# Row filling moved to the last batch of the front phases, and both second-layer phases written batch-ahead

## The chip, the cores and the metric

The kernel is one program on one core of a Trainium2 chip. The metric is the device time of the whole program in microseconds (us). TensorE (PE), VectorE (DVE), ScalarE (ACT), GpSimd (POOL) and SyncE (SP) each run their own instruction stream and meet at semaphores; 16 DMA engines move data, started from the SP, ACT and POOL queues.

## What is computed

Four layers act on x of shape (4, 96, 64, 64), each with a residual. The reference, cut to what the change touches (layer 1, the second convolution layer):

```
x = x + L1(_gn(x))                        # _gn: group norm over 3 channels x 64 x 64
x_dwt  = conv(pad(xn, 2, reflect), dec_filters 6x6, stride 2)      # 4 bands of 32 x 32 per channel
x_ll   = layernorm over channels(x_dwt[:, :, 0]); x_high = the other 3 bands
xz     = x_ll @ in_proj.T -> xc, z ; xc = silu(depthwise 3x3(xc) + b)
x_dbl  = x_proj of xc in 4 scan orders -> dt, B, C  (rows 6, 16, 16)
y      = sum over the 4 orders of the selective scan ; y = layernorm(y) * silu(z)
x_ll   = y @ out_proj.T
attn   = sigmoid(relu(mean(x_high) @ se_w1.T + b1) @ se_w2.T + b2)
out    = transposed conv(cat(x_ll, x_high * attn), rec_w 6x6, stride 2)    # back to 64 x 64
```

Layer 0 has the same scan block at 64 x 64 with other convolutions around it; layers 2 and 3 are attention and feed-forward layers on tokens.

## The kernel before

The program runs phases one after another, each in a block of its own with its own buffers; the next phase begins when every engine has left the last one: `front0`, `scan0`, `back0`, `front1`, `scan1`, `back1`, then the token phase. All data between phases goes through scratch tensors in DRAM. Names in the profile leave the layer number out (`front_xp`, `back_ps`).

**Front phase** (`front_phase`, for both layers, a loop over the B = 4 batches on each engine). It normalises x (`GroupNorm`: VectorE statistics, two TensorE sums, ScalarE logarithm and exponential, a VectorE shift, then one ScalarE pass). In the second layer ScalarE writes the result into the padded square `xp`, VectorE mirrors its borders, and then two engines form the bands: TensorE the whole low band (two products of 36 taps, L1019) and half of band 1 (a third product), VectorE bands 2 and 3 and the other half of band 1 (36 steps of three operations, L1173; a step covers two 1024-element outputs and one of 512). After step 20 VectorE leaves the taps for the channel norm of the low band, which goes VectorE, ScalarE, TensorE and back (L791 to L817), twice. Then TensorE does the projections of the batch (L1038, L1044, L1050; called the main part below), ScalarE drains them and at the end sums bands 1 to 3 and sends `bands` and `pooled` (L1122 to L1125). The next batch's taps may overwrite `band` only when these two have landed (the semaphore `band_sent`). GpSimd turns the rows for the column order (L973), and after each batch stores the turned rows `xct` and the rows of dt, B and C (13 DMAs), and waits until all have landed. After the last batch it also fills rows behind the last sequence, which the scan reads ahead but does not use, with 7 more DMAs (L986 to L990).

**Back phase of the second layer** (`back_phase` with `first` false; the first layer has another function). For each batch: VectorE adds the scan directions (L1496, L1500), TensorE, VectorE and ScalarE do the channel norm over 192 channels (L785 to L817), ScalarE and VectorE the gate (L1445, L1511), TensorE the output projection (L1402); ScalarE computes the attention of the bands and writes all four bands into one padded buffer `pad` (L1453, L1466). Only then the transposed convolution begins, on both engines at once: output pixels are split by parity, TensorE makes three products of 36 taps (L1423), VectorE two outputs of 1024 elements and one of 512, 36 steps (L1533). Then VectorE adds all of them to the residual `xres` and GpSimd sends it.

## Time and profile before

| what | us |
|---|---|
| median of 3 runs | 9261.08 (9249.57 to 9261.73) |
| the profiled execution | 9267.25, its span 9265.7 |
| stage by the trace: first front phase, from start to the next phase's first instruction | 942.8 |
| second front phase | 5854.7 to 6583.2 |
| second back phase | 7821.5 to 8450.3 |
| TensorE, VectorE, ScalarE, GpSimd busy over the span | 88%, 83%, 70%, 59% |

A busy share over the whole span says little here, since each phase has its own limit. The times below are read off the trace as positions in us from the start of the span. A product of TensorE appears with two records for each matrix product, so 36 taps are 72 records.

### The profile page before, as it was taken

The page shows a single profiled execution, that of the slowest core. Times are in us where ns is not written, and L with a number is a line of the kernel's source. Part 1 is how long each engine was busy: PE and PEld are TensorE (multiplying, and loading weights), DVE is VectorE, ACT ScalarE, POOL GpSimd, SP SyncE. Part 2 cuts the span into 40 slices and gives each one's busy share as a digit, 9 for nine tenths or more (in the row PEclk, how much of TensorE's full clock was granted, in tenths as well). Part 3 has the DMA queues.
Part 4 walks back from the last instruction along what each step waited for, and adds up shares of the span by engine and source line. Part 5 has one row for each costly group of instructions (what it writes and reads, how often), then busy time and mean ns, then how long its engine had stood idle before and what let it go on. Part 6 is the DMA issues. An engine that isn't in the chain of part 4 may idle for free. (4 is left out here: it accounts for less than half of the span.)

```text
span 9265.7 us, 123688 instructions
## 1 busy us (share of the span) xinstructions
PE 8124.9 (88%) x33788; PEld 3694.1 (40%) x33788; DVE 7673.9 (83%) x6133; ACT 6522.1 (70%) x11656; POOL 5478.1 (59%) x3094
## 2 busy tenths in 40 slices
PE   8998699999999999999999977788699997867777
PEld 2332344444444444444444432233244443322332
DVE  8887499999999999999999978767399997886555
ACT  2221699999999999999999975211399997012555
POOL 2322499999999999999999970010298896000000
PEclk9999799999999999999999998899799998877777
DMA  1322366565565565566565579210265566110000
GB/s 49 83 77 74 97 152 146 142 159 140 144 159 137 148 156 144 142 154 151 137 156 146 141 169 232 53 50 18 65 153 143 147 147 160 32 48 25 14 16 12
DMA packets 377945, 1046.05 MB, mean 113 GB/s; under 512 B 90652, under 2 KB 93885, under 8 KB 372747
## 3 DMA queue, kind: packets, MB, share of 16 engines
q1 hardware_dynamic: 367884, 977.54, 42.6%
q0 software_dynamic: 8672, 58.64, 2.4%
q10 hardware_dynamic: 896, 4.72, 0.2%
q14 instruction: 358, 2.93, 0.1%
q8 instruction: 135, 2.21, 0.1%
HBM read 815.13 MB, written 225.53 MB: 112 GB/s over the span
## 5 line engine op out<-in xcount | busy, mean ns | idle before, releaser
L682 POOL TENSOR_TENSOR scan_hc<-scan_h,scan_crep 128x1024 f32<-128x1024 f32 x1920 | 4515.7, 2374 | 108.6 <-DVE scan_h L640 93.9
L640 DVE TENSOR_TENSOR_SCAN scan_h<-scan_dA,scan_carry,scan_ps_b 128x1024 f32<-128x1024 f32 x1536 | 3518.4, 2334 | 250.8 <-PE scan_ps_b L348 111.3
L531 ACT ACTIVATE scan_outer<-scan_duT,scan_bT 128x192 f32<-128x192 f32 x6452 | 2459.2, 465 | 0.1
L485 ACT ACTIVATE scan_dA<-scan_drep,scan_rates 128x1024 f32<-128x1024 f32 x1928 | 2235.5, 1160 | 55.7 <-DVE scan_h L640 44.5
L356 PE MATMUL scan_ps_y<-scan_hc,scan_sel 128*64 128x512 f32 x7720 | 2103.8, 624 | 0.0
L348 PEld LDWEIGHTS scan_ps_b<-scan_ident,scan_outer 128*128 128x128 f32 x9632 | 1058.3, 143 | 838.5 <-issue 432.7
L348 PE MATMUL scan_ps_b<-scan_ident,scan_outer 128*128 128x128 f32 x9632 | 1326.6, 281 | 64.9 <-DVE scan_h L640 42.5
L632 DVE TENSOR_TENSOR scan_ps_b<-scan_ps_b,scan_brep 128x1024 f32<-128x1024 f32 x720 | 875.4, 1216 | 202.6 <-PE scan_ps_b L348 201.2
L640 DVE TENSOR_TENSOR_SCAN scan_h<-scan_dA,scan_ps_b 128x1024 f32<-128x1024 f32 x384 | 858.2, 2274 | 102.4 <-PE scan_ps_b L348 96.9
L973 POOL COPY front_xct<-front_xcn 96x512 f32 (+1 forms) x80 | 223.2, 2861 | 1144.1 <-ACT front_xcn L1105 1144.1
L348 PEld LDWEIGHTS scan_ps_b<-scan_ident,scan_duT 128*128 128x128 f32 x5760 | 636.7, 142 | 480.9 <-DVE scan_h L640 253.4
L348 PE MATMUL scan_ps_b<-scan_ident,scan_duT 128*128 128x128 f32 x5760 | 786.7, 280 | 44.0 <-DVE scan_h L640 36.6
L1201 DVE SCALAR_TENSOR_TENSOR front_conv<-front_hp,front_dw,front_conv 96x512 f32<-96x512 f32 x992 | 662.0, 737 | 0.0
L1038 PE MATMUL front_ps<-front_hp,front_w 96*96 (+1 forms) x1440 | 634.2, 597 | 8.3 <-DVE front_hp L1149 8.3
L356 PEld LDWEIGHTS scan_ps_y<-scan_hc,scan_sel 128*64 128x64 f32 x7720 | 384.9, 135 | 328.7 <-issue 315.2
L1019 PE MATMUL front_ps<-front_xp,front_diag 96*96 96x512 f32 x864 | 414.9, 641 | 45.3 <-DVE front_xp L1160 45.3
L1105 ACT ACTIVATE front_xcn<-front_ps,front_cb 96x512 f32<-96x512 f32 x80 | 54.7, 684 | 546.2 <-PE front_ps L1038 546.2
L1173 DVE SCALAR_TENSOR_TENSOR front_band<-front_xp,front_dec,front_band 96x1024 f32<-96x1024 f32 (+1 forms) x420 | 428.3, 1096 | 4.3 <-ACT front_hp L1092 4.3
L1533 DVE SCALAR_TENSOR_TENSOR back_rout<-back_pad,back_rec,back_rout 96x1024 f32<-96x1024 f32 (+1 forms) x420 | 427.9, 1094 | 0.0
L655 POOL TENSOR_TENSOR scan_low<-scan_ex,scan_low 128x1536 f32<-128x1536 f32 x84 | 290.3, 3456 | 204.6 <-ACT scan_low L507 204.6
L1423 PE MATMUL back_ps<-back_pad,back_diag 96*96 96x512 f32 x864 | 384.3, 608 | 18.2 <-ACT back_pad L1466 18.2
L1038 PEld LDWEIGHTS front_ps<-front_hp,front_w 96*96 96x96 f32 x1440 | 233.1, 162 | 403.6 <-issue 403.6
(224 smaller groups left out, 8334.0 us busy)
## 6 DMA issues: line engine op xcount, KB each, us to landing
scan_crep<-scratch_c SPq DMA_DIRECT2D x1296, 256.0 KB, 4.3
scan_drep<-scratch_delta SPq DMA_DIRECT2D x492, 256.0 KB, 7.8
scan_brep<-scratch_b SPq DMA_DIRECT2D x488, 256.0 KB, 5.4
scratch_y<-scan_ysb SPq DMA_DIRECT2D x164, 384.0 KB, 4.4
scan_xu<-scratch_xc SPq DMA_DIRECT2D x84, 512.0 KB, 8.9
scratch_delta<-scan_ex SPq DMA_DIRECT2D x84, 512.0 KB, 5.6
scan_ysb<-scratch_y SPq DMA_DIRECT2D x80, 384.0 KB, 10.9
scan_xu<-scratch_xc SPq DMA_DIRECT2D x168, 128.0 KB, 9.2
```

The source lines that it names most:

```text
L348: last = pe.transpose(ps_b[:, i % 2, blk * P:(blk + 1) * P], src.rearrange("p n d -> p (n d)"), ident[:, :])
L356: last = pe.matmul(ps_y[k * QD:(k + 1) * QD, g, :], sel[:, :], hc[:, i % CRING, k * MM:(k + 1) * MM], start=(pair == 0), stop=(i in LAST), ...
L485: act.activation(dA[:, i % ARING, :], drep[parity][g][:, :], ACT.Exp, scale=rates[parity][:, col:col + 1]).then_inc(exp_done, 1)
L531: last = act.activation(outer[(parity + p) % 2][:, blk, :, n, :], duT[parity][:, blk, :, 0, :], ACT.Copy, scale=bT[parity][:, blk, col:col ...
L632: dve.tensor_tensor(ps_b[:, i % 2, :], ps_b[:, i % 2, :], brep[m % 2][:, :], ALU.mult).then_inc(mul_done, 1)
L640: dve.tensor_tensor_scan(h[:, i % HRING, step], dA[:, i % ARING, step], ps_b[:, i % 2, step], start, ALU.mult, ALU.add).then_inc(scan_done, 1)
L682: pool.tensor_tensor(hc[:, i % CRING, :], h[:, i % HRING, :], crep[slot(pair)][:, :], ALU.mult).then_inc(prod_done, 1)
L1019: last = pe.matmul(ps[0:C, bank, :], diag[:, s, t, :], taps(xpv, t // 6, t % 6, 16 * k, 16), start=(t == 0), stop=(t == 35))
L1038: last = pe.matmul(ps[0:C, h, :], w3[:, t, h * C:(h + 1) * C], hpv[:, ds(j * RJ + (HALO - 1 + t // 3), RJ), HALO - 1 + t % 3:HALO - 1 + t ...
L1173: dve.scalar_tensor_tensor(out=out, in0=src, scalar=dec[:, s, t:t + 1], in1=out, op0=ALU.mult, op1=ALU.add).then_inc(band_step, 1)
L1201: dve.scalar_tensor_tensor(out=out, in0=src, scalar=wt, in1=out, op0=ALU.mult, op1=ALU.add).then_inc(conv_step, 1)
L1533: dve.scalar_tensor_tensor(out=out, in0=src, scalar=rec[:, s, t:t + 1], in1=out, op0=ALU.mult, op1=ALU.add).then_inc(rec_step, 1)
```

## The change

1. *Filling.* The rows behind the last sequence are no longer filled from on-chip buffers after the last batch. GpSimd fills them at the start of the last batch, by 4 DMAs from scratch rows that the first batch wrote. Both front phases use this code.
2. *Second front phase.* The batches are unrolled. There are two `xp` buffers, and the group norm of batch b+1 is spread through batch b: statistics after VectorE's step 20, its variance at step 26, its shift at step 30, the borders at the end; TensorE's two group sums stand after the third product, ahead of the main part; ScalarE's normalising pass stands ahead of its drains of the main part.
3. *Second back phase.* `back_second` takes the place of `back_phase`. Two padded buffers; everything up to the output projection of batch b+1 stands between the pieces of the convolution of batch b, on each engine. The 512-element output of VectorE is cut to its first 18 taps; the other 18 become a fourth, half product of TensorE, and there is one more addition.

```diff
+                    if not more:
+
+                        pool.dma_start(dram["xc"][2 * B], dram["xc"][1]).then_inc(stored, 16)
+                        pool.dma_start(dram["dt"][4 * B:4 * B + 3], dram["dt"][0:3]).then_inc(stored, 16)
+                        pool.dma_start(dram["b"][4 * B:4 * B + 2], dram["b"][0:2]).then_inc(stored, 16)
+                        pool.dma_start(dram["c"][4 * B:4 * B + 1], dram["c"][0:1]).then_inc(stored, 16)
...
-                    if not more:
-                        for k in range(3):
-                            pool.dma_start(dram["dt"][4 * B + k], dtf[0][0:RK, :]).then_inc(stored, 16)
-                        for k in range(2):
-                            pool.dma_start(dram["b"][4 * B + k], dtf[0][RK:RK + NS, :]).then_inc(stored, 16)
-                        pool.dma_start(dram["c"][4 * B], dtf[0][RK + NS:NXD, :]).then_inc(stored, 16)
-                        pool.dma_start(dram["xc"][2 * B].rearrange("(h p) n -> p h n", h=2), xct[:, :, :]).then_inc(stored, 16)
-                    pool.wait_ge(stored, (b + 1) * (16 * NST) + (0 if more else 16 * 7))
+                    pool.wait_ge(stored, (b + 1) * (16 * NST) + (0 if more else 16 * 4))
...
+            xp = [sb(f"xp{i}", [C, XP * XP]) for i in range(2)]
+            xpv = [square(xp[i][:, :], XP) for i in range(2)]
...
+            LOW_AT, VAR_AT, SHIFT_AT = 20, 26, 30
...
+                        if b + 1 < B:
+                            pe.wait_ge(band_out, b * 6 + 3)
+                            gn.tensor(pe, b + 1)
...
+                def normalise(b):
                     gn.scalar(act, b, EPS)
+                    xin = xpv[b % 2][:, 2:2 + XW, 2:2 + XW]
+                    act.activation(xin, square(xt[:, :], XW), ACT.Identity, bias=gn.shift[:, 0:1], scale=gn.rstd[:, 0:1]).then_inc(xn_done, 1)
...
+                            dve.wait_ge(x_loaded, b * 16 + 32)
+                            gn.vector_stats(dve, b + 1)
+                        band_taps(LOW_AT, VAR_AT)
+                        if b + 1 < B:
+                            gn.vector_var(dve, b + 1)
+                        band_taps(VAR_AT, SHIFT_AT)
+                        if b + 1 < B:
+                            gn.vector_shift(dve, b + 1)
+                        band_taps(SHIFT_AT, 36)
+                        if b + 1 < B:
+                            borders(b + 1)
+
                     def depthwise(j, u, t0, t1, done, latest):
...
+def back_second(nc, tag, W, dram):
...
+    NADD = 7
+    HALF_TAPS = 18
+    SUM_AT, CENTRE_AT, SCALE_AT, GATE_AT = 2, 5, 10, 13
...
+                load_rows(0)
+                load_gate(0)
+                load_high(0)
+                load_xres(0)
+                for n in range(1, B):
+                    sp.wait_ge(acc_step, 4 * n)
+                    load_rows(n)
+                    for u in range(2):
+                        sp.wait_ge(gate_done[u], 2 * n)
+                    load_gate(n)
+                    sp.wait_ge(se_sum, 2 * n)
+                    sp.wait_ge(scaled, 3 * n)
+                    load_high(n)
+                    if n > 1:
+                        sp.wait_ge(out_sent, 16 * (n - 1))
+                        load_xres(n - 1)
...
+                def rec_product(b, px, k, i0):
+                    if k == 0 and px == 0:
+                        pe.wait_ge(scaled, 3 * b + 3)
+                        pe.wait_ge(chunk_out, 2 * b + 2)
+                    if b > 0:
+                        pe.wait_ge(rec_add, NADD * (b - 1) + px * 2 + k + 1)
+                    for i in range(i0, 36):
+                        last = pe.matmul(ps[0:C, px * 2 + k, :], diag[:, px * 36 + i, :], rec_src(b, 0, px, i, 16 * k, 16),
+                                         start=(i == i0), stop=(i == 35))
+                    last.then_inc(rec_filled, 1)
+
+                mean_sum(0)
+                squeeze(0)
+                var_sum(0)
+                excite(0)
+                project(0)
+                pe.wait_ge(diag_done, 72)
+                for b in range(B):
+                    more = b + 1 < B
+                    rec_product(b, 0, 0, 0)
+                    if more:
+                        mean_sum(b + 1)
+                        squeeze(b + 1)
+                    rec_product(b, 0, 1, 0)
+                    if more:
+                        var_sum(b + 1)
+                        excite(b + 1)
+                    rec_product(b, 1, 0, 0)
+                    if more:
+                        project(b + 1)
+                    rec_product(b, 1, 1, HALF_TAPS)
...
+                direction_sum(0)
+                for px in range(2):
+                    for i in range(36):
+                        s, t, _, _ = rec_tap(0, px, i)
+                        dve.tensor_scalar(diag[:, px * 36 + i, :], ident[:, :], rec[:, s, t:t + 1], None, ALU.mult).then_inc(diag_done, 1)
+                    if px == 0:
+                        centre(0)
+                scale(0)
+                gate_product(0)
+                for b in range(B):
+                    more = b + 1 < B
+                    dve.wait_ge(scaled, 3 * b + 3)
+                    if b > 0:
+                        wait_alone(dve, rec_add, NADD * b, mark)
+                    dve.wait_ge(chunk_out, 2 * b + 2)
+                    for i in range(36):
+                        for n, (py, px, at, nrows, count) in enumerate(((1, 0, 0, W, 36), (1, 1, 0, W, 36), (0, 1, 16, 16, HALF_TAPS))):
+                            if i >= count:
+                                continue
+                            s, t, _, _ = rec_tap(py, px, i)
+                            out = square(rout[:, px, :] if py else rout01[:, :], W)
+                            src = rec_src(b, py, px, i, at, nrows)
+                            if i == 0:
+                                dve.tensor_scalar(out, src, rec[:, s, t:t + 1], None, ALU.mult).then_inc(rec_step[n], 1)
+                            else:
+                                dve.wait_ge(rec_step[n], b * count + i)
+                                dve.scalar_tensor_tensor(out=out, in0=src, scalar=rec[:, s, t:t + 1], in1=out,
+                                                         op0=ALU.mult, op1=ALU.add).then_inc(rec_step[n], 1)
+                        if more and i == SUM_AT:
+                            direction_sum(b + 1)
+                        if more and i == CENTRE_AT:
+                            centre(b + 1)
+                        if more and i == SCALE_AT:
+                            scale(b + 1)
+                        if more and i == GATE_AT:
+                            gate_product(b + 1)
...
+                    for n, (px, k) in enumerate(((0, 0), (0, 1), (1, 0), (1, 1))):
+                        at = xv[:, 32 * k:32 * k + 31:2, px::2]
+                        dve.wait_ge(rec_filled, b * 4 + n + 1)
+                        dve.tensor_tensor(at, square(ps[0:C, px * 2 + k, :], W), at, ALU.add).then_inc(rec_add, 1)
...
-                back_phase(nc, f"back{k}", False, W, layer)
+                back_second(nc, f"back{k}", W, layer)
```

(`load_rows`, `load_gate`, `load_high` and `load_xres` issue the loads of one batch; `mean_sum`, `var_sum`, `squeeze`, `excite` and `project` are the TensorE parts of the channel norm, attention and projection, and `direction_sum`, `centre`, `scale` and `gate_product` those of VectorE. ScalarE's order in a batch is: squares, logarithms and exponentials of both norms, `hid`, the gate's affine, the sigmoids, the three scaled bands, the projected band.)

GpSimd's last batch of the first front phase before, from its last stores to the end of the phase (`dtf` and `xct` are on-chip, `scratch_` tensors in DRAM):

```order
L983 DMA scratch_c0<-front0_dtf1 16x4096
L986 DMA scratch_dt0<-front0_dtf0 6x4096 x3
L988 DMA scratch_b0<-front0_dtf0 16x4096 x2
L989 DMA scratch_c0<-front0_dtf0 16x4096
L990 DMA scratch_xc0<-front0_xct 96x2x4096
```

and the fill now, which stands between the loop over the first three batches and the first turned rows of the last:

```order
L989 DMA scratch_xc0<-scratch_xc0 48x16384
L990 DMA scratch_dt0<-scratch_dt0 16x4608
L991 DMA scratch_b0<-scratch_b0 16x8192
L992 DMA scratch_c0<-scratch_c0 16x4096
...
L997 COPY front0_xct<-front0_xcn0 96x8x64
...
L997 COPY front0_xct<-front0_xcn0 96x8x64
```

The seven DMAs have gone from the end of the phase; four, from DRAM to DRAM, stand ahead of the last batch's work.

TensorE in the second front phase before, from a batch's second group sum to its third product, which the main part followed:

```order
L757 MATMUL front1_ps<-front1_gn_var,front1_group 96x1
...
L1019 MATMUL front1_ps<-front1_xp,front1_diag 96x512 x72
...
L785 MATMUL front1_ps<-front1_band,front1_mean 96x512
...
L811 MATMUL front1_ps<-front1_cn_sq,front1_mean 96x512
...
L785 MATMUL front1_ps<-front1_band,front1_mean 96x512
...
L811 MATMUL front1_ps<-front1_cn_sq,front1_mean 96x512
L1019 MATMUL front1_ps<-front1_xp,front1_diag 96x512 x36
```

and from the third product of the first batch now:

```order
L821 MATMUL front1_ps<-front1_cn_sq,front1_mean 96x512
L1038 MATMUL front1_ps<-front1_xp0,front1_diag 96x512 x36
L765 MATMUL front1_ps<-front1_gn_mv,front1_group 96x1
L767 MATMUL front1_ps<-front1_gn_var,front1_group 96x1
...
L1060 MATMUL front1_ps<-front1_hp,front1_w3 96x512 x18
L1066 MATMUL front1_ps<-front1_hp,front1_win 96x512 x2
```

The two group sums of the next batch have moved ahead of the main part.

TensorE in the second back phase before, one batch (`cn0`, `cn1` are the norms of the two column halves):

```order
L785 MATMUL back1_ps<-back1_acc,back1_mean 96x512 x4
...
L811 MATMUL back1_ps<-back1_cn0_sq,back1_mean 96x512
...
L811 MATMUL back1_ps<-back1_cn0_sq,back1_mean 96x512
L811 MATMUL back1_ps<-back1_cn1_sq,back1_mean 96x512 x2
...
L1402 MATMUL back1_ps<-back1_gated0,back1_wout 96x512
...
L1402 MATMUL back1_ps<-back1_gated0,back1_wout 96x512
L1402 MATMUL back1_ps<-back1_gated1,back1_wout 96x512 x2
...
L1411 MATMUL back1_ps<-back1_pooled,back1_se1 18x1 x3
...
L1415 MATMUL back1_ps<-back1_hid,back1_se2 96x1 x3
...
L1423 MATMUL back1_ps<-back1_pad,back1_diag 96x512 x108
```

and now, the convolution of the first batch and the beginning of the second's:

```order
L1673 MATMUL back1_ps<-back1_pad0,back1_diag 96x512 x36
L795 MATMUL back1_ps<-back1_acc,back1_mean 96x512 x4
L1657 MATMUL back1_ps<-back1_pooled,back1_se1 18x1 x3
L1673 MATMUL back1_ps<-back1_pad0,back1_diag 96x512 x36
L821 MATMUL back1_ps<-back1_cn0_sq,back1_mean 96x512 x2
L821 MATMUL back1_ps<-back1_cn1_sq,back1_mean 96x512 x2
L1663 MATMUL back1_ps<-back1_hid,back1_se2 96x1 x3
L1673 MATMUL back1_ps<-back1_pad0,back1_diag 96x512 x36
L1651 MATMUL back1_ps<-back1_gated0,back1_wout 96x512 x2
L1651 MATMUL back1_ps<-back1_gated1,back1_wout 96x512 x2
L1673 MATMUL back1_ps<-back1_pad0,back1_diag 96x512 x18
L1673 MATMUL back1_ps<-back1_pad1,back1_diag 96x512 x36
```

The norm, attention and projection of the next batch stand between four products, and the variance sums (`cn0_sq`, `cn1_sq`) come after the second of them.

VectorE in the same batch now, around `scale` (L827) and the gate (L1759):

```order
L827 TENSOR_TENSOR back1_cn0_cen<-back1_cn0_cen,back1_cn0_rstd 96x512 x2
L827 TENSOR_TENSOR back1_cn1_cen<-back1_cn1_cen,back1_cn1_rstd 96x512 x2
L1787 SCALAR_TENSOR_TENSOR back1_rout<-back1_pad0,back1_rec,back1_rout 96x1024 x2
L1787 SCALAR_TENSOR_TENSOR back1_rout01<-back1_pad0,back1_rec,back1_rout01 96x512
L1787 SCALAR_TENSOR_TENSOR back1_rout<-back1_pad0,back1_rec,back1_rout 96x1024 x2
L1787 SCALAR_TENSOR_TENSOR back1_rout01<-back1_pad0,back1_rec,back1_rout01 96x512
L1787 SCALAR_TENSOR_TENSOR back1_rout<-back1_pad0,back1_rec,back1_rout 96x1024 x2
L1787 SCALAR_TENSOR_TENSOR back1_rout01<-back1_pad0,back1_rec,back1_rout01 96x512
L1759 TENSOR_TENSOR back1_gated0<-back1_gated0,back1_gate 96x512 x2
L1759 TENSOR_TENSOR back1_gated1<-back1_gated1,back1_gate 96x512 x2
L1787 SCALAR_TENSOR_TENSOR back1_rout<-back1_pad0,back1_rec,back1_rout 96x1024 x2
```

`scale` of the next batch stands behind tap step 10 and the gate behind step 13, each followed by the taps of the batch in hand.

## Rows read from the trace of the kernel before

**Rows 1.** Busy time by stage, second front and second back phase; columns: stretch and length, PE, PEld, DVE, ACT and POOL busy us with counts, granted clock, DMA share, GB/s

```profile
5850.00:6583.00 733.00, 599.44 (x1296) 213.69 (x1296) 488.61 (x609) 111.29 (x144) 53.05 (x81) 0.90 0.13 35
7877.00:8450.00 573.00, 434.74 (x972) 162.04 (x971) 494.24 (x504) 61.13 (x81) 2.08 (x4) 0.85 0.14 35
```

**Rows 2.** GpSimd in order of time, first front phase's end: start, us, operation

```profile
880.79 0.66 POOL L975 DMA_DIRECT2D scratch_xc<-front_xct  x1 [0.30 <-POOL front_xct L973]
...
942.80 1.38 POOL L648 MEMSET scan_ysb<- 128x1536 f32 x1 [51.87 <-POOLq L2233]
```

**Rows 3.** GpSimd in order of time, second batch of the first front phase

```profile
451.40 0.66 POOL L975 DMA_DIRECT2D scratch_xc<-front_xct  x1 [0.77 <-POOL front_xct L973]
...
483.61 0.51 POOL L968 DMA_DIRECT2D front_xt<-x  x1 [24.74 <-issue]
```

**Rows 4.** Stretches at the first front phase's end, columns as in rows 1

```profile
921.00:936.00 15.00, 0.00 (x0) 0.00 (x0) 0.00 (x0) 0.00 (x0) 0.00 (x0) 0.50 0.27 83
936.00:943.00 7.00, 0.00 (x0) 0.00 (x0) 0.00 (x0) 0.20 (x1) 0.20 (x1) 0.50 0.00 0
```

**Rows 5.** VectorE in order of time, last batch of the second front phase

```profile
6403.26 1.81 DVE L1170 TENSOR_SCALAR front_band<-front_xp,front_dec 96x1024 f32<-96x1024 f32 x3 [0.22 <-DMA scratch_pooled<-front_pool_sum]
6404.98 58.11 DVE L1173 SCALAR_TENSOR_TENSOR front_band<-front_xp,front_dec,front_band 96x1024 f32<-96x1024 f32 x57
6472.61 0.68 DVE L791 TENSOR_TENSOR front_cn_cen<-front_band,front_ps 96x512 f32<-96x512 f32 x1 [9.52 <-PE front_ps L785]
...
6485.12 48.97 DVE L1173 SCALAR_TENSOR_TENSOR front_band<-front_xp,front_dec,front_band 96x1024 f32<-96x1024 f32 x48 [1.07 <-ACT front_hp L1092]
```

**Rows 6.** TensorE in order of time, third and last batch of the second front phase

```profile
6314.04 34.20 PE L1019 MATMUL front_ps<-front_xp,front_diag 96*96 96x512 f32 x72
...
6389.30 0.25 PE L755 MATMUL front_ps<-front_gn_mv,front_group 96*96 96x1 f32 x2
...
6403.09 68.62 PE L1019 MATMUL front_ps<-front_xp,front_diag 96*96 96x512 f32 x144 [12.72 <-DVE front_xp L1160]
...
6481.82 35.51 PE L1019 MATMUL front_ps<-front_xp,front_diag 96*96 96x512 f32 x72
```

**Rows 7.** ScalarE in order of time, the same batches

```profile
6394.20 0.32 ACTq L1125 DMA_DIRECT2D scratch_pooled<-front_pool_sum  x1
...
6398.05 3.82 ACT L1083 ACTIVATE front_xp<-front_xt,front_gn_shift,front_gn_rstd 96x4096 f32<-96x4096 f32 x1 [0.22 <-DVE front_gn_shift L749]
```

**Rows 8.** TensorE in two stretches of the first convolution: length, busy (records), clock

```profile
7876.60:7886.60 10.00, 9.96 (x16) 0.68 0.00 0
7886.60:7972.70 86.10, 86.10 (x201) 1.00 0.00 0
```

**Rows 9.** VectorE's tap operations by form, second back phase

```profile
L1533 DVE SCALAR_TENSOR_TENSOR back_rout<-back_pad,back_rec,back_rout 96x1024 f32<-96x1024 f32 x280 | 345.5, 1272 | 0.0
L1533 DVE SCALAR_TENSOR_TENSOR back_rout<-back_pad,back_rec,back_rout 96x512 f32<-96x512 f32 x140 | 103.3, 738 | 0.0
```

**Rows 10.** VectorE in order of time, second back phase's start and end

```profile
7840.24 3.69 DVE L1496 TENSOR_TENSOR back_acc<-back_row,back_col 96x1024 f32<-96x1024 f32 x2
...
7876.65 1.81 DVE L1530 TENSOR_SCALAR back_rout<-back_pad,back_rec 96x1024 f32<-96x1024 f32 x3 [10.29 <-ACT back_pad L1466]
7878.37 106.98 DVE L1533 SCALAR_TENSOR_TENSOR back_rout<-back_pad,back_rec,back_rout 96x1024 f32<-96x1024 f32 x105
...
8438.77 1.87 DVE L1546 TENSOR_TENSOR back_xres<-back_ps,back_xres 96x512 f32<-96x512 f32 x3
```

**Rows 11.** TensorE's convolution of one batch, second back phase

```profile
8026.73 96.13 PE L1423 MATMUL back_ps<-back_pad,back_diag 96*96 96x512 f32 x216 [4.54 <-ACT back_pad L1466]
```

**Rows 12.** ScalarE's first logarithm and last exponential of a norm

```profile
8006.26 0.59 ACT L800 ACTIVATE back_cn_lnv<-back_ps 96x512 f32<-96x512 f32 x1
...
8012.01 0.63 ACT L802 ACTIVATE back_cn_rstd<-back_cn_lnv 96x512 f32<-96x512 f32 x1
```

**Rows 13.** The load of `xc` issued at 7826.8: count, KB, us to landing

```profile
back_xc<-scratch_xc SPq DMA_DIRECT2D x1, 768.0 KB, 11.0
```

More of the change, by code:

```diff
@@ L921, in front_phase, with batches @@
             w_steps = 9 + 2 * 36
+        def batches(eng, run):
+            if first:
+                with eng.Fori(0, B) as b:
+                    run(b)
+            else:
+                for b in range(B):
+                    run(b)
         with nc.Block() as block:
@@ L1004, in _, with batch @@
                 pe.wait_ge(w_built, w_steps)
-                with pe.Fori(0, B) as b:
-                    gn.tensor(pe, b)
+                def batch(b):
+                    if first or b == 0:
+                        gn.tensor(pe, b)
                     if first:
@@ L1019, in band_product @@
                                 last = pe.matmul(ps[0:C, bank, :], diag[:, s, t, :],
[L1020 removed]
+                                                 taps(xpv[b % 2], t // 6, t % 6, 16 * k, 16), start=(t == 0), stop=(t == 35))
                             last.then_inc(band_filled, 1)
@@ L1060, in _ @@
                                 pe.matmul(ps[0:C, 4, :], pw[:, 1, :], conv5[u][:, 1, :], start=False, stop=True).then_inc(s12_filled, 1)
+                batches(pe, batch)
             @block.scalar
@@ L1081, in _ @@
                     else:
-                        xin = square(xp[:, :], XP)[:, 2:2 + XW, 2:2 + XW]
-                        act.activation(xin, square(xt[:, :], XW), ACT.Identity, bias=gn.shift[:, 0:1], scale=gn.rstd[:, 0:1]).then_inc(xn_done, 1)
+                        if b == 0:
+                            normalise(b)
                         act.wait_ge(band_sent, 32 * (b + 1))
@@ L1125, in _ @@
                         act.dma_start(dram["pooled"][ds(b * C, C)], pool_sum[:, :]).then_inc(band_sent, 16)
+                batches(act, batch)
             @block.vector
@@ L1549, in back_first @@
+                batches(dve, batch)
 def back_first(nc, tag, W, dram):
```

545 lines of the change are left out of this document (220 added, 325 removed).

## The prediction

> **What bounds the kernel now.** I read the busy times by stage first. In the second front phase TensorE is busy 599 of 733 us and VectorE 489, in the second back phase 435 and 494 of 573 [rows 1]: both engines work, yet neither is full, so these phases are bound by what one waits for from the other. The first front phase's batches are not changed; only its end is. Then I read each engine in order of time through one batch, to see which wait ends last.
>
> In the first front phase GpSimd issues its last stores from 880.8, and the next phase starts at 942.8 [rows 2]; in between almost nothing computes. The transfers end at 936.0, and 6.8 us more pass until the next phase [rows 4].
>
> In the second front phase call E the end of the main part, 6389.3, where the group sum follows it [rows 6]. TensorE then idles 12.7 us and starts the two low-band products at 6403.1, which take 68.6; VectorE starts its taps at 6403.3, and what it waited for was not the group norm but the landing of `pooled`, issued at 6394.2 [rows 5 to 7]. VectorE is done with 20 steps after 59.9 us and waits 9.5 for the products and the mean; from its first `centre` 9.2 us pass to the third product (6472.6 to 6481.8) and 12.5 until it taps again. The third product takes 34.2 or 35.5, the main part 41.1 (6348.2 to 6389.3) [rows 5, 6].
>
> In the second back phase all four convolutions and what lies between take 564.0 us (7876.65 to 8440.6). Of each batch VectorE's taps are 1.7 + 107.0, and TensorE's three products, 96.1, lie beside them [rows 10, 11]. The chain of norm, gate and attention between two convolutions is bare.
>
> **The fill.** Removed at the first front phase's end: 7 of 20 DMAs, and by their shapes 4.2 of 9.9 MB. A batch without the fill is in the trace: in the second one the first store is issued at 451.4 and the wait for all has ended at about 483.0, where the next load goes out: 31.6 us [rows 3]. So the last batch ends at 880.8 + 31.1 (I take half a us off for the queue) = 911.9, plus 6.8 to the next phase, 918.7 against 942.8: **24.1 us less**. Bounds: 20 (that batch's stores met free engines) and 28 (the last 15 us move at a DMA share of 0.27, which a few uneven transfers leave behind [rows 4]). In the second front phase the same DMAs are small; what goes is their issue, six at 0.5 and one at 0.66 [rows 3]: **3.6 us less**.
>
> Added: the copy of 4.2 MB from DRAM to DRAM in the last batch. The trace has none. At the slowest sustained rate there, 83 GB/s [rows 4], it lasts 50 us of a batch of 214.7 ((880.8 - 451.4) / 2 [rows 2, 3]). Its four issues stand ahead of GpSimd's turned rows, where GpSimd waits for ScalarE. SP's stores of `xcn` share the engines; with two buffers one may be late by a chunk, 26.8 us (an eighth of a batch), before ScalarE waits. So the cost is between 0 and 50 - 26.8 = 23 us, and I take 0, since those 83 GB/s came at a DMA share of only 0.27 and a copy spread over all engines should be nearer to the full rate.
>
> **Second front phase.** Between E and the next taps stands the landing of `pooled`, and that stays: 13.9 us [rows 5 to 7]. TensorE, with a second `xp`, starts at E. Its products, warm, take 68.6 less the slow start, worth 3.6 (below) = 65.0, and are done at E + 65.0. VectorE is done at 13.9 + 59.9 = E + 73.8, so it is now the later one, and TensorE waits about 8 us for `centre`. From E to the next E: 13.9 + 59.9 + 9.2 to the third product + 36.0 for it (32.4 warm and the slow start) + 2.1 until the main part starts (copy 0.6, two group sums and two small VectorE operations between) + 41.1 + 1.2 = **163.4**. The 1.2: VectorE issues the shift 4 steps of 3.06 us after the variance, so 13.6 after the product; the normalising pass takes 3.8 [rows 7], a table load 1.3, two drains 1.4, so TensorE's `wx` products wait until 20.4 where they would start at 19.2. VectorE itself reaches the variance at 12.5 + 5.2 + 18.4 = 36.1 after `centre` and waits for the sums at 46: no loss, as its last ten steps end long before the next E.
>
> The first batch gains nothing ahead and pays the 3.3: 155.4 becomes 158.7. The last has no next norm: 160.1. Total 158.7 + 2 x 163.4 + 160.1 = 645.6 against 660.4 before (5898.1 to 6558.5): **14.8 less**. One table load of 1.3 on the first norm's chain goes too, since the first layer's back phase leaves the right set: **1.3 less**. Bounds for the phase without the fill: 8 (the ramp and the waits of ScalarE dearer) and 25.
>
> **Second back phase.** VectorE loses 18 operations of 512 elements. A step of three takes 106.98 / 35 = 3.06; by form 1272 + 1272 + 738 ns less an overlap of 75 each [rows 9, 10], so the short one is worth 0.66 and the two-output step 2.39. Taps: 1.8 + 17 x 3.06 + 18 x 2.39 = 96.8, 12 less.
>
> TensorE: 201 records in 86.1 us are 0.428 each, after 10 us at clock 0.68 [rows 8]. Thus a 36-tap product is 30.9, the half one 15.4, a group of four small matmuls 3.4, and a burst that starts slow costs 96.1 - 216 x 0.428 = 3.6 more [rows 11].
>
> Now the order decides. Let TensorE start at 0: first product 34.4, mean sums 3.4, squeeze 0.3, second product 30.9: the variance sums start at 69.0. The first half is summed at 70.8, ScalarE's logarithm, table load and exponential take 2.5, the second half's are done 3.9 later (8006.3 to 8012.6 is 6.4 for both [rows 12]) at 77.2. VectorE, which has come to `scale` after step 10 at about 53, stands there **some 20 us**; a shorter wait of 5 us stands at `centre`, for the mean sums. `scale` ends at 78.5. Behind it: 3 steps 9.2, gate 2.5, 4 steps 12.2, 18 steps 43.0, together 66.9, so the taps end at 145.4 and TensorE, idle since about 128, gets its bank back with the first addition 0.7 later. A batch costs **146.1** where it cost 150. The last batch has no norm inside: TensorE 34.4 + 2 x 30.9 + 15.4 = 111.6 after 0.7, then the four last additions, 3.6: 116.0. Sum: 145.4 + 2 x 146.1 + 116.0 = 553.6 against 564.0: **10.4 less**.
>
> The start: before, the sums began at 7840.2 and the taps 36.4 us later [rows 10], behind 72 `diag` operations. Now the sums wait for `row`, `xc` and `col`; the third lands about where `xc` did, at 7826.8 + 11.0 = 7837.8 [rows 13], with `diag` moved into the waits of the norm and no table loads in the first one (ScalarE's set is loaded ahead). Following the chain gives a start at about 7869.7: **7.0 less**; 3 if the loads land later.
>
> The granted clock of a burst: after 4.5 us idle the first 10 us already ran at 0.68, between the levels 1.2 and 2.4 GHz [rows 8, 11], so an idle time of 17 us costs the same 3.6, and the sum stands. The Trainium skill (TensorE: Matmul & The Clock Gate, "HAM oscillation — how this bites in real kernels") says that a kernel whose bursts are parted by waits drops to the lower clock each time and pays the ramp anew; applied to each new gap here, that also slows the third product. By the rule TensorE ends a batch at 132 rather than 128, and since VectorE ends at 145 the sum would be the same; the trace agrees on the ramp.
>
> **Sum.** 24.1 + 3.6 + 14.8 + 1.3 + 10.4 + 7.0 = 61.2. The profiled execution goes from 9267.3 to 9206; it lies 6.2 above the median of the runs, so I predict 9261.1 - 61.2 = **9200**.
>
> **Rivals.** *(a) The back phase hides its chain in full.* If `scale` did not wait, TensorE would bound a batch: 108.0 + 3.6 + three groups of 3.4, waits 5: about 128, three times 18 less: 9146. Against it stands the order: the variance sums come behind two products. *(b) The front phase gets its whole group norm back.* If `pooled` landed before E, VectorE would start at E, TensorE's 65.0 and 1.0 would stand in place of 73.8, and a batch would be 155.6, three times 7.8 less: 9177. Against it: the sum that `pooled` carries is computed only after the main part. *(c) Slower.* The copy from DRAM crowds SP's stores in the first front phase until ScalarE's drains wait. It takes 20 us or more to cancel the gain there and over 61 to turn the whole: the copy would have to run over 61 + 27 = 88 us on ScalarE's path, at under 48 GB/s. Then, say, 9280. *(d) The waits eat both rewritten phases* (third product slow, VectorE's steps longer with two chains only): 24 + 4 remain, 9233.
>
> **How the numbers follow.** Forecast 0.80, (a) 0.04, (b) 0.04, (c) 0.02, (d) 0.07, something near no change 0.03. The bounds of the terms give 33 to 86 less, so the range is 9175 to 9228. A difference under 0.2% (18.5 us) is about what a measurement of this kernel cannot tell from none; faster 0.95, within 0.2% 0.03, slower 0.02.
>
> **What would show it.** The second phase starts at about 919; `front` batches of 163 with VectorE's taps starting 13 to 14 us after the main part on `pooled`; TensorE waiting 8 us for `centre`; in `back` VectorE idle 5 us at `centre` and 20 at `scale`, TensorE idle 17 at a batch's end. The prediction is wrong if the phase end stays near 940, if VectorE does not stand at `scale`, or if drains wait for `sent` in the last batch.

## The result, and the profile after

The changed kernel takes 9173.9 us (median of 4 runs, 9171.5 to 9182.9) against 9256.5 (4 runs, 9249.6 to 9261.7): ratio 0.991, 95% interval 0.990 to 0.993, or 83 us less. The forecast was 61 less, from 33 to 86. The time itself lies 1 us under the lower end that was stated, 9175; as a difference it lies inside, since the median of the kernel before was 9261.1 when the forecast was written and is 9256.5 in this measurement. The profiled execution of after took 9171.5; from the one of before it is 95.7 away, more than between the medians, so the two traces exaggerate. Sorted by stage (each time from one phase's first instruction to the next phase's), with all thirteen profiled executions of this study at hand:

| stage | before | after | change | forecast | other executions of the same code |
|---|---|---|---|---|---|
| first front phase (start of scan) | 942.8 | 917.6 | -25.2 | -24.1 | old fill 936.1 to 943.1 (5), new 914.9 to 920.0 (8) |
| first scan and back, unchanged | 4911.9 | 4906.5 | -5.5 | 0 | 4901.5 to 4913.6 |
| second front phase | 728.5 | 702.6 | -25.8 | -19.7 | before 727.1 to 729.8 (4), after 702.1 to 702.9 (4) |
| second scan, unchanged | 1238.3 | 1234.3 | -4.0 | 0 | 1233.3 to 1239.4 |
| second back phase | 628.8 | 606.0 | -22.8 | -17.4 | before 628.6 to 629.1 (5), after 604.5 to 606.4 (5) |
| token phase, unchanged | 815.4 | 803.0 | -12.4 | 0 | behind the old back phase 815.4 to 815.6 (5), behind a new one 803.0 to 816.3 (8) |

By means over all executions the first row is 939.7 to 916.9, 22.7 less. The three changed stages then give 22.7 + 25.8 + 22.8 = 71, and 22 of the 95.7 us lie in code that did not change.

GpSimd in the last batch of the first front phase (start, duration, engine, line and operation, in brackets the idle time before it and what ended it; all timelines below read so), with ScalarE's first instruction of the next phase below:

```profile
698.66 0.51 POOL L989 DMA_DIRECT2D scratch_xc<-scratch_xc  x1 [24.24 <-DMA scratch_c<-front_dtf]
...
700.14 0.49 POOL L992 DMA_DIRECT2D scratch_c<-scratch_c  x1
...
881.32 0.67 POOL L999 DMA_DIRECT2D scratch_xc<-front_xct  x1 [0.30 <-POOL front_xct L997]
...
917.56 1.28 ACT L475 ACT_TABLE_LOAD   x1 [32.36 <-PEq L2266]
```

The copy goes out at 698.7 to 700.1, and the last batch's first store at 881.3, where it stood at 880.8 before [rows 2]. What the copy did to the transfers, by windows (length, busy times with counts, clock, DMA share, GB/s):

```profile
699.00:704.00 5.00, 5.00 (x13) 1.89 (x12) 5.00 (x9) 0.68 (x1) 1.63 (x4) 1.00 1.19 419
704.00:709.00 5.00, 5.00 (x13) 1.82 (x12) 5.00 (x8) 0.28 (x1) 0.00 (x0) 1.00 0.69 236
709.00:714.00 5.00, 5.00 (x13) 1.77 (x12) 5.00 (x8) 2.21 (x5) 4.35 (x2) 1.00 0.88 279
714.00:719.00 5.00, 5.00 (x13) 1.87 (x12) 5.00 (x8) 1.14 (x1) 0.85 (x1) 1.00 0.20 68
```

4.2 MB are through in about 15 us, in a stretch with few other transfers. The three windows average 311 GB/s at a DMA share of 0.92; the 419 of the first is no rate that was reached, as its share of 1.19 shows: a window counts a packet whole where it starts, and more was started there than could end there. VectorE and TensorE stay full. ScalarE, in the whole of the last batch, never waits for a store: it waits 110.8 us for the products of L1060 in the main part, where it waited 110.9 for them before.

The second front phase, one batch. TensorE, from one end of the main part (E = 6023.94) to the next (6185.06):

```profile
6023.94 66.09 PE L1038 MATMUL front_ps<-front_xp,front_diag 96*96 96x512 f32 x144
...
6097.84 2.02 PE L821 MATMUL front_ps<-front_cn_sq,front_mean 96*96 96x512 f32 x2 [6.96 <-ACT front_cn_sq L806]
...
6106.09 34.28 PE L1038 MATMUL front_ps<-front_xp,front_diag 96*96 96x512 f32 x72
6141.04 0.33 PE L765 MATMUL front_ps<-front_gn_mv,front_group 96*96 96x1 f32 x2 [0.68 <-ACT front_band L1126]
6141.87 0.33 PE L767 MATMUL front_ps<-front_gn_var,front_group 96*96 96x1 f32 x2 [0.49 <-DVE front_gn_var L754]
6142.11 17.36 PE L1060 MATMUL front_ps<-front_hp,front_w 96*96 96x512 f32 x36
...
6164.46 15.62 PE L1060 MATMUL front_ps<-front_hp,front_w 96*96 96x512 f32 x36
...
6185.06 20.36 PE L1038 MATMUL front_ps<-front_xp,front_diag 96*96 96x512 f32 x44
```

It starts the products at E (E + 13.8 before [rows 6]). VectorE in the same batch, and its start in the next:

```profile
6036.68 1.81 DVE L1211 TENSOR_SCALAR front_band<-front_xp,front_dec 96x1024 f32<-96x1024 f32 x3 [22.64 <-DMA scratch_pooled<-front_pool_sum]
...
6096.45 0.67 DVE L801 TENSOR_TENSOR front_cn_cen<-front_band,front_ps 96x512 f32<-96x512 f32 x1
...
6141.41 0.15 DVE L751 TENSOR_TENSOR front_gn_dev<-front_gn_mv,front_ps 96x1 f32<-96x1 f32 x1 [8.49 <-PE front_ps L765]
...
6198.39 1.81 DVE L1211 TENSOR_SCALAR front_band<-front_xp,front_dec 96x1024 f32<-96x1024 f32 x3 [23.21 <-DMA scratch_pooled<-front_pool_sum]
```

It starts at E + 12.7 and E + 13.3, both times on `pooled`, as in [rows 5], reaches `centre` with no idle time before it, and TensorE waits 7.0 us for what follows from it (ScalarE's squares). The order of who waits has turned over, as forecast.

The name `pooled` needs a word. The semaphore counts both stores, and in the kernel before, around the same place (6380 to 6420), they were (KB, us from issue to landing):

```profile
scratch_bands<-front_band ACTq DMA_DIRECT2D x1, 1152.0 KB, 7.9
...
scratch_pooled<-front_pool_sum ACTq DMA_DIRECT2D x1, 1.1 KB, 9.0
```

`pooled` is tiny and was issued 0.5 us behind `bands` from the same queue. So the wait ends on `pooled`, but what takes the time is most likely the megabyte ahead of it; no run has moved the one store without the other.

The second back phase, one batch, TensorE, then VectorE:

```profile
7952.21 34.23 PE L1673 MATMUL back_ps<-back_pad,back_diag 96*96 96x512 f32 x72 [14.83 <-DVE back_xres L1802]
7986.28 3.60 PE L795 MATMUL back_ps<-back_acc,back_mean 96*96 96x512 f32 x8
...
8029.52 1.11 PE L1663 MATMUL back_ps<-back_hid,back_se 18*96 18x1 f32 x6 [4.90 <-ACT back_hid L1709]
8030.56 34.33 PE L1673 MATMUL back_ps<-back_pad,back_diag 96*96 96x512 f32 x72
...
8068.16 15.62 PE L1673 MATMUL back_ps<-back_pad,back_diag 96*96 96x512 f32 x36
8098.24 32.91 PE L1673 MATMUL back_ps<-back_pad,back_diag 96*96 96x512 f32 x72 [14.47 <-DVE back_xres L1802]
```
```profile
7988.20 1.28 DVE L801 TENSOR_TENSOR back_cn_cen<-back_acc,back_ps 96x512 f32<-96x512 f32 x2 [8.20 <-PE back_ps L795]
...
8025.51 1.29 DVE L827 TENSOR_TENSOR back_cn_cen<-back_cn_cen,back_cn_rstd 96x512 f32<-96x512 f32 x2 [19.04 <-ACT back_cn_rstd L812]
8029.36 1.29 DVE L827 TENSOR_TENSOR back_cn_cen<-back_cn_cen,back_cn_rstd 96x512 f32<-96x512 f32 x2 [2.56 <-ACT back_cn_rstd L812]
...
8097.41 2.48 DVE L1802 TENSOR_TENSOR back_xres<-back_ps,back_xres 96x512 f32<-96x512 f32 x4
```

VectorE stands 8.2 us at `centre` and 19.0 + 2.6 at `scale`. TensorE stands 14.5 at the end, until VectorE's first addition frees its bank: 146.0 us from start to start (before: [rows 10, 11]).

### The profile page after: what moved, and what is told of

Its sections match the earlier page's. It is cut to its first block and busy times, and to the rows that moved or that the text cites. A ratio compares the mean times of both kernels' runs of the same rounds, so it can differ in the third digit from the quotient of the medians.

```text
span 9170.0 us, 122557 instructions
## 1 busy us (share of the span) xinstructions
PE 8143.1 (89%) x33932; PEld 3708.8 (40%) x33932; DVE 7631.6 (83%) x6065; ACT 6499.1 (71%) x11640; POOL 5514.3 (60%) x3089
## 5 line engine op out<-in xcount | busy, mean ns | idle before, releaser
L997 POOL COPY front_xct<-front_xcn 96x512 f32 (+1 forms) x80 | 257.0, 3283 | 1055.8 <-ACT front_xcn L1137 1055.8
L1060 PE MATMUL front_ps<-front_hp,front_w 96*96 (+1 forms) x1440 | 639.5, 601 | 8.2 <-DVE front_hp L1197 8.2
L1673 PE MATMUL back_ps<-back_pad,back_diag 96*96 96x512 f32 x1008 | 451.7, 610 | 45.2 <-DVE back_xres L1802 44.4
L1060 PEld LDWEIGHTS front_ps<-front_hp,front_w 96*96 96x96 f32 x1440 | 234.3, 163 | 405.5 <-issue 405.5
L1787 DVE SCALAR_TENSOR_TENSOR back_rout<-back_pad,back_rec,back_rout 96x1024 f32<-96x1024 f32 x348 | 381.2, 1171 | 0.0
```

Source lines behind the costliest of these rows:

```text
L1060: last = pe.matmul(ps[0:C, h, :], w3[:, t, h * C:(h + 1) * C], hpv[:, ds(j * RJ + (HALO - 1 + t // 3), RJ), HALO - 1 + t % 3:HALO - 1 + t ...
L1673: last = pe.matmul(ps[0:C, px * 2 + k, :], diag[:, px * 36 + i, :], rec_src(b, 0, px, i, 16 * k, 16), start=(i == i0), stop=(i == 35))
```

## The experiments

Every ratio below is to the kernel before, with its 95% interval, and 0.001 is 9.3 us. The changed kernel was not run beside the later ones, but the kernel before was, with medians of 9257.2 and 9258.5, so "less than the changed kernel" is a difference of medians that holds within some 2 us of drift, besides the noise of each. Three kernels each carry one part of the change alone.

**The fill alone.** The kernel before with this edit, in both front phases:

```diff
+                    if not more:
+                        pool.dma_start(dram["xc"][2 * B], dram["xc"][1]).then_inc(stored, 16)
+                        pool.dma_start(dram["dt"][4 * B:4 * B + 3], dram["dt"][0:3]).then_inc(stored, 16)
...
                     with pool.Fori(0, NJ // 2) as jj:
...
-                    if not more:
-                        for k in range(3):
-                            pool.dma_start(dram["dt"][4 * B + k], dtf[0][0:RK, :]).then_inc(stored, 16)
...
```

> The kernel before with the fill alone in its new place and form. My theory: the whole of the gain at the first front phase's end (25.2 us between the two traces) and 3.8 us in the second front phase come with it, 29 us in all, and the token phase keeps its 815 us or moves by chance. Rival: the copy is what also shortens the unchanged phases (22 us in the two profiled executions, some 9 us of the medians), then 38 us or more.

Measured: 9231.3 us, 0.9972 (0.9962 to 0.9981), 26 us less. Stages: 920.0 at the first front phase's end, 724.8 in the second (3.7 less), 815.4 in the token phase. The theory holds; 38 lies outside the interval.

**The second front phase's new form alone** (old fill, old back phase):

> The kernel before with the second front phase's rewritten form alone (two xp tiles, the group norm of the next batch inside the batch; old fill, old back phase). My theory: 22 us less (25.8 in the trace of the change, less 3.8 that belong to the fill's issues), batches of 162, VectorE's taps 13 us behind the main part on pooled. Rival, the forecast's own smaller sum: 16 us less; the rest was chance of that execution.

Measured: 9231.5 us, 0.9977 (0.9968 to 0.9986), 21 us less. The stage: 705.5, 22.9 less. The ratio holds both sums, but the stage, which repeats within 3 us from execution to execution, is 22.9 less where the smaller sum asked for 16: the forecast's terms for this phase were too small, and it was not chance.

**The second back phase's new form alone:**

> The kernel before with the rewritten second back phase alone. My theory: 23 us less in that phase (7 at its start, 16 in its batches) and nothing elsewhere. Rival: the token phase behind it, unchanged in code, is 12 us shorter because of what the back phase leaves (TensorE's clock at its start), then 35 us less.

Measured: 9230.8 us, 0.9977 (0.9968 to 0.9986), 21 us less; 35 is outside the interval. The stage: 604.5, 24.3 less. The token phase took 806.0 in the profiled execution, 9.4 less, which is what the rival had in mind; but that execution, 9220.3, is the fastest of eleven, and the last experiment below shows how far this phase varies.

The three parts sum to 68.5 by the ratios and 78 by the medians, where the whole is 83 (67 to 96) by its own: they add up within what can be told.

**Does `scale` bound a back batch?** The changed kernel with one line changed:

```diff
-    SUM_AT, CENTRE_AT, SCALE_AT, GATE_AT = 2, 5, 10, 13
+    SUM_AT, CENTRE_AT, SCALE_AT, GATE_AT = 2, 5, 17, 19
```

> The changed kernel with scale and gate_product of the next batch moved from behind steps 10 and 13 to behind steps 17 and 19. My theory: VectorE's wait of 19 + 2.6 us at scale is the bound of a back batch; gone, its taps end 21 us earlier, TensorE's own 131.5 us bound a batch instead of 146 and the idle 14.8 at its end goes: 3 x 14.5 = 44 us less than the changed kernel. Rival: the wait only moves (VectorE then waits for the products, or TensorE for the gate), and under 10 us is left of it.

Measured: 9124.3 us, 0.9859 (0.9844 to 0.9874), 50 us less than the changed kernel by the medians. The stage: 551.5, 54.5 less. VectorE, second batch:

```profile
7963.38 1.28 DVE L801 TENSOR_TENSOR back_cn_cen<-back_acc,back_ps 96x512 f32<-96x512 f32 x2 [5.80 <-PE back_ps L795]
...
8002.95 1.28 DVE L827 TENSOR_TENSOR back_cn_cen<-back_cn_cen,back_cn_rstd 96x512 f32<-96x512 f32 x2
8004.53 1.29 DVE L827 TENSOR_TENSOR back_cn_cen<-back_cn_cen,back_cn_rstd 96x512 f32<-96x512 f32 x2 [0.30 <-ACT back_cn_rstd L812]
...
8051.20 1.88 DVE L1802 TENSOR_TENSOR back_xres<-back_ps,back_xres 96x512 f32<-96x512 f32 x3
8059.12 0.69 DVE L1802 TENSOR_TENSOR back_xres<-back_ps,back_xres 96x512 f32<-96x512 f32 x1 [6.04 <-PE back_ps L1673]
```

The wait of 19.0 is gone, the one of 2.6 is 0.3, and now VectorE waits for TensorE's last product at the end (6.0). The ends of the last additions lie 128.4 and 127.3 us apart. TensorE bounds the batch at the 128 that rival (a) of the prediction had worked out for just this case. The gain beyond the expected 44 is, by the trace, the slow start: the three stops at a batch's end were 44.4 us together, and the products behind them are some 8 us shorter. At a batch's end TensorE no longer stops, and from 7810 to 8190 its granted clock is 0.97, where it was 0.92 in the changed kernel:

```profile
7810.00:8190.00 380.00, 365.30 (x859) 139.28 (x858) 340.42 (x332) 57.81 (x78) 1.20 (x2) 0.97 0.16 40
```
```profile
7810.00:8247.00 437.00, 377.89 (x868) 143.00 (x867) 345.83 (x339) 57.80 (x78) 1.20 (x2) 0.92 0.14 36
```

**Does `pooled` bound a front batch?** The changed kernel, ScalarE's sums and its two stores moved from behind both halves of the main part to between them:

```diff
                                 act.activation(order_view(dtf[o][:, :], o, j * RJ, RJ, W), ...
+                            if not first and u == 0:
+                                act.wait_ge(band_out, b * 6 + 3)
+                                act.wait_ge(band_step, (b + 1) * 108)
+                                for s in range(1, 4):
...
+                                act.dma_start(dram["pooled"][ds(b * C, C)], pool_sum[:, :]).then_inc(band_sent, 16)
```

> The changed kernel with the channel sums and the two stores of bands and pooled between the two halves of the main part instead of behind it. My theory: the landing of pooled (VectorE idle 23 us, its taps 13 us behind the main part) is what holds the second front phase at 162 a batch; with the stores out 12 us earlier VectorE starts with TensorE, the two products' 66 bound the stretch, and a batch is 155.6: 3 x 6.5 = 20 us less than the changed kernel. Rival: ScalarE, standing there for the last taps, drains the second half late, and the gain is eaten: within 5 us of the changed kernel.

Measured: 9154.7 us, 0.9889 (0.9874 to 0.9904), 19 less than the changed kernel. The stage: 676.9, 25.7 less. VectorE and TensorE at the start of the third batch:

```profile
6171.62 1.81 DVE L1210 TENSOR_SCALAR front_band<-front_xp,front_dec 96x1024 f32<-96x1024 f32 x3 [8.35 <-DMA scratch_pooled<-front_pool_sum]
...
6240.05 0.68 DVE L801 TENSOR_TENSOR front_cn_cen<-front_band,front_ps 96x512 f32<-96x512 f32 x1 [8.59 <-PE front_ps L795]
```
```profile
6018.45 66.09 PE L1038 MATMUL front_ps<-front_xp,front_diag 96*96 96x512 f32 x144
...
6173.09 66.06 PE L1038 MATMUL front_ps<-front_xp,front_diag 96*96 96x512 f32 x144
```

VectorE starts 1.5 us before E, waits 8.6 for the products again, and the batches are 154.6 and 155.9: rival (b)'s 155.6, and its 7.8 a batch were 6.5 and 6.8. ScalarE waits 6.8 us in the middle for the last taps, and no drain of the second half is late on TensorE's side. From the third E to the next phase it gains 12: 7 in the last batch, and 5 behind it, where the last stores end earlier. The edit moves `bands` together with `pooled`, so it shows what the two stores cost where they stood, not which of them.

**Both together:**

> The early stores of pooled together with scale and gate behind steps 17 and 19. My theory: both add up, 20 + 50 = 70 us less than the changed kernel, about 9104. Rival: part of the 50 was the token phase's chance, then 60 or less.

Measured: 9098.7 us, 0.9823 (0.9810 to 0.9837), 75 less than the changed kernel. They add up; the rival's 60 or less did not come.

**Excite later.** The kernel with both, and:

```diff
                         var_sum(b + 1)
-                        excite(b + 1)
                     rec_product(b, 1, 0, 0)
                     if more:
+                        excite(b + 1)
                         project(b + 1)
```

> The kernel with both, and the excite matmuls of the next batch moved behind TensorE's third product. With scale late, TensorE bounds a back batch, and it stands idle 4.9 us for ScalarE's hidden layer behind the logarithms and table loads, and starts slowly after it (33.1 to 34.5 for 72 products that take 31.1 warm). My theory: 3 x 7 = 21 us less than the kernel with both. Rival: VectorE, whose own work is 116 a batch and waits 5 for the last product, becomes the bound before that, and at most 3 x 3 = 9 are left.

Measured: 9084.8 us, 0.9812 (0.9798 to 0.9825), 14 less than the kernel with both. The stage: 538.2, 13.3 less. Neither number was right; the two intervals overlap, so it is the stage that tells. TensorE's wait of 4.9 is gone and the third product is warm:

```profile
7968.87 3.60 PE L821 MATMUL back_ps<-back_cn_sq,back_mean 96*96 96x512 f32 x8
7972.30 31.07 PE L1672 MATMUL back_ps<-back_pad,back_diag 96*96 96x512 f32 x72
8003.30 0.66 PE L1662 MATMUL back_ps<-back_hid,back_se 18*96 18x1 f32 x6
...
8007.40 15.62 PE L1672 MATMUL back_ps<-back_pad,back_diag 96*96 96x512 f32 x36
8024.70 34.49 PE L1672 MATMUL back_ps<-back_pad,back_diag 96*96 96x512 f32 x72 [1.69 <-DVE back_xres L1801]
```

but TensorE now waits 1.7 us for VectorE at the end of a batch, so both are near the bound: 121.5 and 124.9 us from start to start. The 3.4 between these two are the slow start of one product, 34.5 in the last line where the same product of the batch before took 31.1, behind a wait of 1.7 us in both cases. This is the fastest kernel here, 174 us under the kernel before and 89 under the changed one.

**How much room had the copy?** The changed kernel with three more copies of 3.1 MB ahead of the small ones:

```diff
                         pool.dma_start(dram["xc"][2 * B], dram["xc"][1]).then_inc(stored, 16)
+                        for i in range(3):
+                            pool.dma_start(dram["y"][i], dram["xc"][1]).then_inc(stored, 16)
```

> The changed kernel with three more copies of the same 3.1 MB from DRAM to DRAM in the last batch of the first front phase (into rows of y that are written anew later): 13.6 MB of copying instead of 4.2. My theory: the copy is hidden by the batch's 215 us with room to spare, the phase ends within 3 us of the changed kernel's 917.6. Rival: the copies crowd SP's and GpSimd's stores; if 4.2 MB were near that point, the phase ends 20 us or more later.

Measured: 9173.2 us, 0.9915 (0.9901 to 0.9929), the changed kernel's time; the phase ends at 915.7.

```profile
704.00:714.00 10.00, 10.00 (x25) 3.64 (x24) 10.00 (x15) 3.68 (x5) 6.35 (x2) 1.00 0.93 315
714.00:724.00 10.00, 10.00 (x25) 3.71 (x24) 10.00 (x16) 0.68 (x1) 0.58 (x1) 1.00 0.99 328
...
734.00:744.00 10.00, 9.15 (x22) 3.20 (x21) 9.73 (x15) 1.36 (x2) 3.98 (x2) 1.00 0.90 323
744.00:754.00 10.00, 10.00 (x25) 3.71 (x24) 10.00 (x17) 1.97 (x2) 0.00 (x0) 1.00 0.16 61
```

13.6 MB take some 45 us, while all transfers together run at 315 to 328 GB/s. The limit shows: ScalarE waits once, 7.0 us, for a store of the phase, and TensorE's busy time falls to 9.15 of 10 us in one window. The end of the phase does not move, so the copy had room for three more.

**The unchanged stages.** Both kernels again, as they are, one execution each:

> The kernel before once more, unchanged, for its stages. The token phase, the same code everywhere, took 815.4, 815.4 and 815.6 us behind the old second back phase and 803.0 to 814.5 in seven executions behind the rewritten one. Theory A: it goes with the back phase ahead of it, and this execution shows 815 again. Theory B: it is chance of the execution (where TensorE's granted clock falls and rises), and this one may show anything from 803 to 816.

> The changed kernel once more, unchanged. Its changed phases should repeat within 2 us (917.6, 702.6 and 606.0), the unchanged ones (4906.5, 1234.3, 803.0) need not. If the token phase is not 803 again, the 12 us of it are not the change's own.

> A third execution of the kernel before, unchanged: 815 in the token phase again by theory A, anything from 803 to 816 by theory B.

Measured: before again 9244.0 and 9269.8 us, with 815.4 us in the token phase both times; the changed kernel again 9179.0, with 816.3. The stretch of 600 us, from 200 us after the token phase's start, in the changed kernel's two executions and in one of before:

```profile
8567.00:9167.00 600.00, 449.40 (x1410) 183.12 (x1408) 322.45 (x601) 313.83 (x568) 0.00 (x0) 0.81 0.05 14
```
```profile
8561.00:9161.00 600.00, 467.69 (x1399) 187.06 (x1399) 316.26 (x588) 311.39 (x564) 0.00 (x0) 0.76 0.05 14
```
```profile
8627.00:9227.00 600.00, 467.37 (x1400) 187.29 (x1399) 316.70 (x589) 311.38 (x562) 0.00 (x0) 0.76 0.05 14
```

The same code at a granted clock of 0.81 or 0.76. So the 12.4 us of the two traces are not the change's own: its second execution lacks them. Theory A falls short, since the phase takes 816.3 behind the rewritten back phase too, and so does theory B, pure chance: behind the old back phase it is 815.4 to 815.6 in five executions of three kernels; behind a rewritten one it varies, 810 on the mean of eight. By these means some 5 us may belong to the change. Why the clock is steadier behind the old one stays open.

## Why the prediction was right, and where its terms were off

- **The fill at the first phase's end: right.** 24.1 forecast, 25.2 in the traces, 22.7 on the mean. The reason for taking the copy at nothing was the right one, and the numbers for it stood in the row: 83 GB/s at a share of 0.27 would be 307 at a full share (an estimate), and 311 at 0.92 were measured. So the rate behind the bound of 23 us was nearly four times too slow. ScalarE never waited for a store in the last batch, the third of the prediction's signs of being wrong. Rival (c) needed under 48 GB/s on ScalarE's path.
- **The fill's issues in the second front phase: right.** 3.6 forecast, 3.7 measured with the fill alone.
- **The table load: right.** 1.3 forecast; from the second group sum to the first product it is 6.3 us (5859.96 to 5866.26), where it was 7.5 (5890.51 to 5898.01).
- **The front batches: right in order, the term too small.** 14.8 forecast; the four batches took 639.5 us (5866.2 to 6505.8), 20.9 less. The first from its taps to E, then E to E, they were 157.7, 161.1, 162.7 and 158.1, where 158.7, 163.4, 163.4 and 160.1 stood. The landing was 12.7 and 13.3 against 13.9, and the third product 34.3 to 35.2 against 36.0 (it does not start as slowly as taken); `centre` to third product was 9.6 (9.2 taken).
- **The 1.2 for ScalarE's drains: the step failed.** No product waits for a drain: the `wx` products follow the ones before them at once. What is there instead is 1.75 us in the main part's first half, 17.36 where 15.6 stood, and it is a slow start (the last section).
- **The back batches: right in order, the term too small.** 10.4 forecast; TensorE's first product to the last addition took 548.4 us (7809.3 to 8357.7), 15.6 less: 142.9, 146.0, 144.7 and 114.8 against 145.4, 146.1, 146.1 and 116.0. In the first batch TensorE comes straight from the projection and its first product is warm, 31.1 instead of 34.4, a start the forecast took as slow in all. VectorE's waits were 6.9 to 9.8 at `centre` (5 forecast) and 21.6 at `scale` (20), TensorE's at the end 14.5 to 15.1 (17). One reason for the last is that the third product starts slowly as well (33.7 to 34.3), so that TensorE ends a batch at 131.6 (7952.21 to 8083.78), which the prediction had beside its own 128 and rightly took as free.
- **The back phase's start: right.** 7.0 forecast, 6.9 measured (48.3 from the phase's first instruction to the first product, 55.2 before).
- **The unchanged stages: not forecast.** The text put nothing on them. 22 us of the two traces lie there, at most some 5 of them the change's.

Both mis-sized terms lean the same way, by 11 us together, and with the token phase's 5 that is most of the distance from 61 to 83. The rest is within the interval. The range had little room on this side, and the text does not show how it was added up: the back batches have no bounds of their own there, and the copy's cost of up to 23 is not in it. Rivals (a) and (b) were rightly set low for this kernel, and their prices were about right: each came true once one line or one block was put elsewhere. What the text held against (b), that the sum in `pooled` is computed only after the main part, was an order in the code and no limit: the sums fit between the two halves of the main part.

## What to carry to other kernels

Place work of the next batch by the time at which its input is there, not by where its own chain is short: `scale` behind step 10 kept VectorE standing 21.6 us, behind step 17 the wait was 0.3 and the kernel 50 us faster, more than the change's own gain in that phase and at the fill together. Where a wait ends on a transfer, look at what its issue, and the transfer itself, is queued behind. A single pair of traces can hold over a fifth of its difference in code that nobody touched, so set every stage against a second execution.

## What the runs showed of the hardware

The clock can fall without a long wait. Between the third product and the main part TensorE does two group sums of one column, with gaps of 0.7 and 0.5 us, and then:

```profile
6142.00:6146.00 4.00, 4.00 (x8) 0.58 0.02 4
6146.00:6150.00 4.00, 4.00 (x11) 1.00 0.00 0
```

The first four us run at 0.58 of 2.4 GHz, so near the level of 1.2, and cost 1.75 us. In the kernel before, where the product went straight into the main part, the first half took 15.6:

```profile
6180.35 15.61 PE L1038 MATMUL front_ps<-front_hp,front_w 96*96 96x512 f32 x36
```

The idle 14.5 us at a back batch's end cost 1.8 to 3.1 us (32.9 and 34.2 for 72 records that take 31.1 warm), and the idle 4.9 in its middle about as much (33.7 to 34.3). The Trainium skill (TensorE: Matmul & The Clock Gate, "HAM oscillation — how this bites in real kernels") has each burst behind a wait pay the ramp anew; for these waits the traces agree. Behind the shorter wait of 1.7 us in the kernel with excite later, one first product was slow (34.5) and one was not (31.1).

With a copy from DRAM to DRAM under way the transfers ran at 311 GB/s over 15 us, and at 328 over 10 us with four such copies, where the stores from SBUF had moved 83 at a share of 0.27 [rows 4].

GpSimd's two copies of `xct` in the main part's first half took 13.8 us (3.2 before), where VectorE runs the last taps and the border copies of the next batch, which themselves took 2.3 us for four (0.6 before):

```profile
6160.72 13.79 POOL L997 COPY front_xct<-front_xcn 96x512 f32<-96x512 f32 x2 [120.83 <-ACT front_xcn L1137]
```
```profile
6172.35 2.29 DVE L1181 COPY front_xp<-front_xp 96x64 f32<-96x64 f32 x4
```

It cost nothing here. What the two share was not tried.
